# Output projection over densely packed heads, softmax sums by way of DRAM, and the key-score mask moved from TensorE to GpSimd

### Which function is being tuned?

```python
q = layernorm(x) @ Wq
k, v = split(concat(ctx, layernorm(x)) @ Wkv)          # 1024 keys, heads of 16
dots = q @ k.T * 16 ** -0.5
dots = where(key > query + 512, -inf, dots)            # causal among the tokens
x = x + tanh(g_xattn) * ((softmax(dots) @ v) @ Wout + bout)

t = layernorm(x)
gates = softmax((t @ w_red) @ normalized(wg).T)
e = argmax(gates)                                      # one expert per token
y = gelu(t @ w1[e] + b1[e]) @ w2[e] + b2[e]
x = x + tanh(g_ffn) * y * gates[e]
```

### Which lines change?

The key scores lose their mask matmul. Instead GpSimd sets the exponentials above the diagonal to zero in SBUF, four operations a quad, and the value matmuls of groups 2 and 3 wait for them. The value matrices hold 1.0 in all 16 columns behind the values, so that each head has its sum in row 32h+16. The raw output of a quad is copied by DMA: 16 rows of each head go into two dense tiles `pk` of 128 rows (eight heads each), and one row of sums per head goes to DRAM. After the last quad the sums are read back as 128x64, VectorE inverts them in one operation, they go to DRAM again and are spread by 16 DMAs over the rows of each head. GpSimd multiplies two tiles in place of four, and the output projection contracts two dense tiles of 128 in place of four tiles with 16 used rows in 32. The bias is added to x by GpSimd. The tail's steps lie later by one or two.

```diff
-                    pool.memset(vs[p][:], 0.0).then_inc(ones_set, 1)
-                    pool.wait_ge(ones_set, (1 + QUADS) * p + 1)
-                    for q in range(QUADS):
-                        pool.memset(vs[p][:, q, :, :, DH + SN * q:DH + SN * (q + 1)], 1.0).then_inc(ones_set, 1)
-                        pool.wait_ge(ones_set, (1 + QUADS) * p + q + 2)
+                    pool.memset(vs[p][:], 1.0).then_inc(ones_set, 1)
...
-        TAIL_ROW = {(1, 2): 0, (1, 4): 1, (1, 6): 2, (1, 8): 3, (2, 13): 7, (3, 5): 8}
-        TAIL_COL = {(2, 6): 4, (2, 8): 5, (2, 10): 6}
+        TAIL_ROW = {(1, 4): 0, (1, 6): 1, (1, 8): 2, (1, 10): 3, (2, 14): 7, (3, 6): 8}
+        TAIL_COL = {(2, 7): 4, (2, 9): 5, (2, 11): 6}
...
+                def repack(n, q):
+                    sp.wait_ge(o_out, n + 1)
+                    for h in range(HQ):
+                        o, r = 64 * (q % 2) + DH * h, raw[q % 2]
+                        sp.dma_start(pk[q // 2][o:o + DH, :], r[32 * h:32 * h + DH, :]).then_inc(pk_in[q % 2], 16)
+                        sp.dma_start(sums_d[HQ * q + h:HQ * q + h + 1, :], r[32 * h + DH:32 * h + DH + 1, :]).then_inc(pk_in[q % 2], 16)
+
+                def collect(tb):
+                    for p in range(2):
+                        sp.wait_ge(pk_in[p], 2 * PK * (tb + 1))
+                    sp.dma_start(lc[:], sums_d.rearrange("h (c n) -> (h c) n", c=CH)).then_inc(l_in, 16)
+
+                def spread(tb):
+                    sp.wait_ge(l_inv, tb + 1)
+                    sp.dma_start(inv_d.rearrange("h (c n) -> (h c) n", c=CH), li[:]).then_inc(l_st, 16)
+                    sp.wait_ge(l_st, 16 * (tb + 1))
+                    for k in range(KC):
+                        for h in range(P // DH):
+                            o = P // DH * k + h
+                            sp.dma_start(hT[DH * h:DH * (h + 1), k, :], inv_d[o:o + 1, :].to_broadcast([DH, T])).then_inc(r_in, 16)
...
                         if q == 0 or not last:
                             wait(sp, col_done, cols_r.start(b, first) if q == 0 else cols_r.count(b, kind, "exp", q - 1, 15, 0))
                             load_stack(sp, ar, parts_d, bn, qn)
                             wait(sp, pv_done, 4 * n)
                             load_v(sp, ar, v_d, bn, qn)
+                        if q == 1 and not first:
+                            sp.wait_ge(ot_done, KC * b)
+                        if not (first and q == 0):
+                            repack(n - 1, (q - 1) % QUADS)
+                        if q == 0 and not first:
+                            collect(b - 1)
...
                         if not (last and q == QUADS - 1):
                             send_shift((q + 1) % QUADS, cols_r.count(b, kind, "shift", q))
+                        if q == 0 and not first:
+                            spread(b - 1)
...
+                repack(B * QUADS - 1, QUADS - 1)
+                collect(B - 1)
                 for w in range(4):
                     if w >= 2:
                         sp.wait_ge(w1_lo[w - 2], 1)
                     load_w1(sp, c, w1, w, w1_in)
+                    if w == 0:
+                        spread(B - 1)
...
-                def gather(b, q):
-
-                    pool.wait_ge(o_out, QUADS * b + q + 1)
-                    if q > 1:
-                        pool.wait_ge(l_out, (QUADS - 1) * b + q - 1)
-                    pool.tensor_tensor(lsum[:], osb[:] if q == 1 else lsum[:], raw[q][:], ALU.add).then_inc(l_out, 1)
-
                 def divide(tb):
 
-                    for q in range(QUADS):
-                        pool.wait_ge(r_out, QUADS * tb + q + 1)
-                        pool.tensor_tensor(ot[q][:], raw[q][:], hT[:, q % 2, :], ALU.mult).then_inc(ot_done, 1)
+                    pool.wait_ge(x_in, 16 * (tb + 1))
+                    pool.tensor_tensor(xres[:], xres[:], c["boutb"][:].unsqueeze(1).to_broadcast([P, NB, D]), ALU.add).then_inc(xb_done, 1)
+                    pool.wait_ge(r_in, 16 * (P // DH) * KC * (tb + 1))
+                    for k in range(KC):
+                        pool.tensor_tensor(ot[k][:], pk[k][:], hT[:, k, :], ALU.mult).then_inc(ot_done, 1)
...
+                def clear(b, kind, q, g):
+
+                    for k, at in enumerate((0, 512) if g == 2 else (0, 2 * P)):
+                        diagonal = pr[g % 2][:, :, at:at + P]
+                        pool.wait_ge(col_read, cols_r.count(b, kind, "exp", q, 4 * g + 3, k if g == 2 else 0))
+                        pool.sem_inc(passed_pool, 1)
+                        pool.affine_select(out=diagonal, in_=diagonal, compare_op=ALU.is_ge, fill=0.0, base=0,
+                                           pattern=[[0, HQ], [1, P]], channel_multiplier=-1).then_inc(cleared, 1)
...
                 def body(b, first, last):
+                    kind = (first, last)
                     for q in range(QUADS):
-                        n = b * QUADS + q
-                        if q >= 2:
-                            gather(b, q - 1)
+                        if q in (1, 3):
+                            split_w2(b, q // 2)
+                        clear(b, kind, q, 2)
+                        clear(b, kind, q, 3)
                         if q == 0 and not first:
-                            gather(b - 1, QUADS - 1)
                             divide(b - 1)
...
-                def sums(tb, part):
...
+                def inverse_sums(tb):
+
+                    dve.wait_ge(l_in, 16 * (tb + 1))
+                    dve.reciprocal(li[:], lc[:]).then_inc(l_inv, 1)
...
-                            if q == 0 and u in SUMS and not first:
-                                sums(b - 1, SUMS[u])
+                            if (q, u) == (0, 12) and not first:
+                                inverse_sums(b - 1)
...
                         ins = pe.matmul(ps[:, at:at + nq], ks[q][0:SROWS + MROWS, h, kb * P:(kb + 1) * P],
-                                        qs[q][0:SROWS + MROWS, h, q0:T], start=True, stop=not causal)
-                        if causal:
-                            ins = pe.matmul(ps[:, at:at + P], c["identb"][:], c["mask_k"][:], start=False, stop=True)
+                                        qs[q][0:SROWS + MROWS, h, q0:T], start=True, stop=True)
                     ins.then_inc(col_done, 1)
 
-                def values(exped, q, g, parts=(0, 1)):
+                def values(n, exped, q, g, parts=(0, 1)):
 
                     pe.wait_ge(col_read, exped)
+                    if g >= 2:
+                        pe.wait_ge(cleared, 4 * n + 2 * (g - 2) + parts[-1] + 1)
...
-                    for q in range(QUADS):
-                        ins = pe.matmul(ps[:, 0:D], ot[q][:, n * P:(n + 1) * P], c["wout"][:, q, :], start=q == 0, stop=q == QUADS - 1)
+                    for k in range(KC):
+                        ins = pe.matmul(ps[:, 0:D], ot[k][:, n * P:(n + 1) * P], c["wout"][:, k, :], start=k == 0, stop=k == KC - 1)
```

More of the change, by code:

```diff
@@ L20 @@
 HQ = HEADS // QUADS
-SN = DH // QUADS
+CH = 8
+PK = 16 * 2 * HQ
 NB = T // P
@@ L436, in attend @@
         mT = [sb(f"mT{p}", [MROWS, T], BF16) for p in range(2)]
-        osb = sb("osb", [P, T], F32)
-        lsum = sb("lsum", [P, T], F32)
-        ot = [sb(f"ot{q}", [P, T], F32) for q in range(QUADS)]
+        raw = [sb(f"raw{p}", [P, T], F32) for p in range(2)]
+        pk = [sb(f"pk{k}", [P, T], F32) for k in range(KC)]
+        ot = [sb(f"ot{k}", [P, T], F32) for k in range(KC)]
+        lc = sb("lc", [P, T // CH], F32)
+        li = sb("li", [P, T // CH], F32)
         xres = sb("xres", [P, NB, D], F32)
@@ L470, in attend @@
         skip = sb("skip", [1, E], F32)
-        ge, gs = (a[0:1, 0:TILES * E].rearrange("p (t e) -> p t e", e=E) for a in (lsum, osb))
-        b1n = osb[0:E * FC, 0:P]
+        ge, gs = (a[0:1, 0:TILES * E].rearrange("p (t e) -> p t e", e=E) for a in raw)
+        b1n = raw[1][0:E * FC, 0:P]
         te = sb("te", [1, TILES], F32)
@@ L488, in attend @@
         col_done, col_read = sem("col_done"), sem("col_read")
-        pv_done = sem("pv_done")
+        pv_done, cleared = sem("pv_done"), sem("cleared")
         shift_made, shift_in = sem("shift_made"), sem("shift_in")
-        o_out, l_out, l_inv, r_out, ot_done = (sem(n) for n in ("o_out", "l_out", "l_inv", "r_out", "ot_done"))
-        raw = [osb] + ot[1:]
+        pk_in = [sem(f"pk_in{p}") for p in range(2)]
+        o_out, l_inv, r_in, ot_done, xb_done = (sem(n) for n in ("o_out", "l_inv", "r_in", "ot_done", "xb_done"))
+        l_in, l_st = sem("l_in"), sem("l_st")
         x_in = sem("xres_in")
@@ new lines, in split_w2 @@
+                def split_w2(b, k):
+                    v = c["W2"][:, bass.ds(b * (FC * 2 * D) + k * FC * D, FC * D)].rearrange("p (k a n) -> p k a n", a=2, n=D)
+                    t = stage[k][:].rearrange("p (k n) -> p k n", n=D)
+                    pool.wait_ge(w2_in[k], 16 * (b + 1))
+                    pool.sem_inc(passed_pool, 1)
```

(40 more changed lines are left out.)

60 lines of the change are left out of this document (16 added, 44 removed).

### Where does the old version spend its time?

The page is one execution under the profiler, slowest core; times in us unless marked ns, Lnnn a source line. Parts: engine busy times, 40 slices in busy tenths (PEclk is TensorE's granted clock), DMA queues, the critical chain, the costliest instruction groups (busy, mean ns, idle before and its releaser), DMA issues. The chain is left out here.

```text
span 1317.9 us, 29188 instructions
## 1 busy us (share of the span) xinstructions
PE 1184.6 (90%) x9266; PEld 677.4 (51%) x9267; DVE 872.5 (66%) x1493; ACT 718.7 (55%) x1585; POOL 296.7 (23%) x275
## 2 busy tenths in 40 slices
PE   3998987999999999999999999999998429999997
PEld 1655552443544544444534444444442318999997
DVE  7443327778768768768768867867861636666765
ACT  1554550767567567566566566666666514444443
POOL 5433330001202202202202202202202421111111
PEclk9999995999999999999999999999999659999999
DMA  3599951747438437437536635634401646666663
GB/s 128 218 296 261 353 233 53 129 68 125 70 62 142 73 54 123 98 54 120 101 53 109 113 53 105 117 53 96 76 2 57 232 157 229 237 227 230 224 232 112
DMA packets 85381, 180.36 MB, mean 137 GB/s; under 512 B 11534, under 2 KB 52177, under 8 KB 79058
## 3 DMA queue, kind: packets, MB, share of 16 engines
q1 hardware_dynamic: 81874, 171.24, 52.2%
q0 software_dynamic: 3456, 8.46, 1.8%
HBM read 91.36 MB, written 46.35 MB: 104 GB/s over the span
## 5 line engine op out<-in xcount | busy, mean ns | idle before, releaser
L683 DVE TENSOR_REDUCE nm<-psA 128x1 f32<-128x640 f32 (+3 forms) x512 | 510.8, 1017 | 156.5 <-PE psA L987 153.6
L943 ACT ACTIVATE wide<-psS 128x512 f32<-128x512 f32 (+1 forms) x896 | 451.3, 573 | 245.2 <-PE psS L1007 126.4
L1004 PE MATMUL psS<-W 104*128 104x512 bf16 (+3 forms) x1024 | 298.7, 347 | 25.0 <-ACT wide L943 23.8
L1016 PE MATMUL psO<-wide,W 128*32 128x512 f32 (+3 forms) x2048 | 229.3, 532 | 0.0
L1004 PEld LDWEIGHTS psS<-W 104*128 104x128 bf16 x1024 | 92.4, 98 | 241.3 <-ACT wide L943 183.3
L985 PE MATMUL psA<-W 96*128 96x512 bf16 x512 | 201.8, 394 | 12.2 <-PEq L178 7.5
L986 PE MATMUL psA<-W 96*128 96x128 bf16 (+3 forms) x512 | 157.3, 307 | 0.0
L1344 ACT ACTIVATE g<-fH,b1T 128x128 f32<-128x128 f32 x320 | 91.5, 369 | 117.7 <-PE fH L1433 112.3
L1433 PE MATMUL fH<-hh,wide 128*128 128x128 bf16 x1920 | 122.1, 221 | 5.0 <-DVE hh L1370 5.0
L1433 PEld LDWEIGHTS fH<-hh,wide 128*128 128x128 bf16 x1920 | 115.2, 99 | 7.4 <-issue 5.7
L987 PE MATMUL psA<-mask_q,identb 128*128 128x128 bf16 x512 | 115.1, 225 | 0.0
(11 more groups left out here) (167 smaller groups left out, 1384.2 us busy)
## 6 DMA issues: line engine op xcount, KB each, us to landing
wide<-W SPq DMA_DIRECT2D x40, 1024.0 KB
W<-qk_parts SPq DMA_DIRECT2D x192, 128.0 KB, 5.2
qk_parts<-part SPq DMA_DIRECT2D x16, 1152.0 KB, 5.4
v_quads<-vs SPq DMA_DIRECT2D x8, 2048.0 KB, 7.6
W<-v_quads SPq DMA_DIRECT2D x32, 512.0 KB, 6.9
W<-qk_parts SPq DMA_DIRECT2D x192, 64.0 KB, 4.6
stage<-in_L_ffn_w_dram SPq DMA_DIRECT2D x16, 512.0 KB, 7.6
wide<-in_L_ffn_w_dram SPq DMA_DIRECT2D x4, 2048.0 KB, 7.8
```

Source lines behind the costliest of these rows:

```text
L683: dve.tensor_reduce(nm[q % 2][:, i, h:h + 1], ps[:, 0:TM + (i + 1) * P], AX.X, ALU.max, negate=True).then_inc(row_read, 1)
L943: act.activation(pr[g % 2][:, h, 512 * k:512 * k + width(bank)], psS[cols_r.bank(kind, "exp", q, u, k)][:, 0:width(bank)], ACT.Exp).then_i ...
L1004: ins = pe.matmul(ps[:, at:at + nq], ks[q][0:SROWS + MROWS, h, kb * P:(kb + 1) * P], qs[q][0:SROWS + MROWS, h, q0:T], start=True, stop=not ...
L1016: ins = pe.matmul(psO[32 * h:32 * h + 32, q0:T], vq[q][:, kb, h, :], pr[g % 2][:, h, at:at + T - q0], start=kb == 0, stop=kb == KB - 1)
```

### How fast was the old version?

| | before |
|---|---|
| time, median of 3 runs | 1320.26 us |
| profiled execution, its own time | 1319.6 us |
| its span | 1317.9 us |
| TensorE (PE) busy | 1184.6 us, 90% |
| VectorE (DVE) busy | 872.5 us, 66% |
| ScalarE (ACT) busy | 718.7 us, 55% |
| GpSimd (POOL) busy | 296.7 us, 23% |
| one attention batch, 546 to 649 us: PE, DVE, ACT, POOL busy | 98.34, 78.32, 64.68, 20.38 us of 103 |
| between attention and experts, 1020 to 1080 us: PE busy | 17.76 us of 60 |

### Faster or slower?

Slower: a run takes 1.2% more time than it did.

The changed kernel took 1336.33 us (median of 4 runs, 1335.14 to 1337.85) against 1320.11 us (median of 4) for the kernel before: ratio 1.0125, 95% interval 1.0107 to 1.0142, so 16 us slower. The forecast was 1302 us, with 1328 us as the upper end of its range.

The account below looks back on a forecast made before the run. Attention was taken as bound by one ring of TensorE, ScalarE and VectorE. Gains of 43 us (20 masks, 20 projection, 3 setup) against costs of 25 (10, 8, 7) gave -18 us, so 1302 us, range 1275 to 1328; faster 0.75.

Parts of the forecast that it names:

- The ring of three engines: In the eight attention batches TensorE, ScalarE and VectorE wait in program order; work off TensorE pays only where it is late.
- 40 us from masks and projection: In attention, two gains on TensorE: 20 us from removed mask matmuls and 20 us from the shorter output projection.
- the mask half: 512 mask matmuls removed from the last two groups of key blocks, holding TensorE about 31 us; 20 us counted back.
- the projection half: Output projection from four matmuls to two per tile, about 32 us less on TensorE; 20 us counted.
- The 3 us of setup: Setup of the kernel gets shorter, a gain of 3 us.
- The clears cost 10 us: GpSimd's 128 diagonal clears, 1.25 us each, before the value matmuls: 0.3 us of stall a quad, 10 us.
- Eight steps almost hide the four crossings of DRAM: Sums cross DRAM four times before the division in each batch, almost hidden: 1 us a batch, 8 us.
- The rival named in the prediction: Division late at the projection, TensorE stands 6 us a batch, clears 1 us a quad: about 1345 us; slower 0.20.
- At the end the sums cost 7 us net: After the last batch, last gather to projection grows from 11 to about 20 us, partly returned by the shorter projection.

Follow-up runs that it names:

- the later tail: Projection four steps later in the next batch, rest of the tail two to four: changed kernel 1270.25 us; same places on the kernel before, 1309.73 us.

### Why was the prediction wrong?

The change made the kernel 16 us slower; 18 us faster was forecast. The main cause is that the division by the softmax sums comes later: the sums cross DRAM through one queue, TensorE stands 4.7 to 5.9 us in front of the projection in each of seven batches and then runs at half clock for 3 to 6 us, which costs 48.6 us of attention and eats all that the change gave there; and the end of attention grew from 59.0 to 78.6 us.

1. *The ring of three engines bounds attention, and removed work pays only where TensorE is late: 40 us from masks and projection.* The direction was right and the size was too small. With the projection moved four steps later, so that nothing stands, the mask half was worth 29.5 us (749.7 us of attention with the masks on TensorE, 720.2 us without) and the projection half 27.9 us (777.6 us with the old projection, 749.7 us with the dense one), 57 us together. How much of the 27.9 us is TensorE's is open: the same half took 43 us of inverses and shuffles off VectorE in attention (46.7 to 3.8 us busy), which the prediction did not count. The 3 us of setup were 1.3. With the tail left in place and the wait for the division taken away, attention took 739.2 us against 789.2 before.

2. *The clears cost 10 us.* They cost nothing that shows: a clear took 0.637 us, not 1.25, and the value matmuls waited 1.6 us for clears in the whole run. They do delay the last scatter, which stands behind them in GpSimd's program: with the masks back the end was 4.0 us shorter.

3. *Eight steps almost hide the four crossings of DRAM: 1 us a batch, 8 us.* This is the step that failed. The sums were taken as a few short transfers. In the trace they are a row of issues on one queue between loads of the next quad: in one batch the sums are fetched at 426.27 us, inverted at 430.79, stored at 431.36, and spread by sixteen DMAs whose issue takes 7.26 us. The divided tiles were ready at 444.1 us, 13.3 us after the inverse began, and TensorE was free for them at 439.5. The rival named in the prediction had this stand, at 6 us a batch, and was right in that half; its other half, clears of 1 us a quad, did not come. (Its 1345 us does not follow from its own terms: 48 us in place of 8 and 32 in place of 10 would turn 1302 into 1364.) Multiplying without the inverse sums, and so without that wait, brought back 48.6 us, 6.9 us a batch.

4. *A stand costs its own length.* The prediction priced waits so, without saying it. Filling the stand with 22 useless matmuls left the wait as it was and still brought back 16.2 us, 2.3 us a batch, because the clock stayed at 1.00 where it had fallen to 0.50. That is half of the 32.6 us for which the changed kernel ran at half clock behind its seven stands. The idle time ahead of the projection in the batches, 34.5 us, and these 16.2 us add up to 50.7, close to the 48.6 us that came back without the wait.

5. *At the end the sums cost 7 us net.* It was 19.6 us, and not by the sums alone: the path from the last values to the projection, forecast to grow from 11 to about 20 us, became 30.4. Two chains were lengthened together: the sums (projection 30.4 us behind the last copy in place of 11.4) and the w1 loads, of which two were issued at the last copy before, and now one 11.2 us and the next 26.5 us after it. Shortening only the first (transfers ahead of the loads, projection 21.1 us behind the copy) took 2.4 us off the end; taking the division's wait away took nothing. Moving the loads, the splits and the transfers together, with the later tail in both kernels, took 17.4 us off.

6. *What the place of the tail is worth by itself* was not in the prediction. The later tail gave the kernel before 11.5 us. That kernel had stands of its own behind ScalarE's normalizations in some batches (in one TensorE was busy for 1.67 of 4 us, and then had a clock of 0.57); its clock was at half for 17 us of attention, and never with the later tail. Of the 67.6 us that the later tail gave the changed kernel, 48.6 are the division's if the two simply add; the other 19 us would be place, and only the 11.5 us of the kernel before were shown separately.

Shown on the chip: the division's wait, the clock's part, the worth of the two halves, the two chains at the end. Left open: the share of TensorE and of VectorE in the projection half; why two large spreads in place of sixteen small ones made attention 5.7 us longer with the later tail (725.9 against 720.2 us) and 7.5 us shorter with the tail in its place; and what the clears would cost on the kernel before in a better order; the one tried made it 39 us longer, because the clears stood behind the division and the scatter.

### What carries over to other kernels?

When a change takes work from the late engine and sends a small result by way of DRAM, price the path by the issues on its queue and by what is queued around them, not by bytes, and place the consumer behind the measured arrival: four steps later turned 1336 us into 1270. A stand of TensorE can cost more than its length, here by the half clock behind it, so look for the granted clock below 1.00 in small windows before counting matmuls. At a seam between stages list all chains that meet there; here shortening one brought 2.4 us, moving all of them 17.4 us.

### What did the runs show of the hardware?

- Behind seven stands of 4.7 to 5.9 us TensorE's granted clock was 0.50 for 3.0 to 6.1 us, although matmuls ran without a pause; 22 matmuls that nobody needs, issued into each stand, kept it at 1.00 and shortened the whole kernel by 15 us (1336.33 to 1321.11).
- A DMA issue on SyncE's queue took 0.45 us in the spread of sixteen, and 7.26 us in all, with 32 KB each landing in 1.8 us. Two DMAs of 256 KB took 1.31 us to issue, but the division that waits for them started no earlier (442.17 against 441.63 us), with twelve loads running beside them.
- A DMA from DRAM can repeat each of eight rows over sixteen partitions in one transfer, 128 partitions in all.
- GpSimd's selection on 128x512 f32 took 0.637 us, half of its addition of the same size (1.25 us).
- A store of 32 KB issued behind a 2 MB load took 6 us to land at the end of attention; the median over all eight such stores was 1.5 us.
